# Order of the last steps of two spectral mixers and the first steps of the experts behind them

**Profile.** How to read it: one execution, slowest core, us unless ns; L and a number is a source line. 1 busy time by engine, 2 the same in 40 slices (tenths; PEclk the granted TensorE clock), 3 DMA queues, 4 the chain that set the end, 5 groups by cost and what they waited for, 6 DMA issues and landing times.

```text
span 815.9 us, 28108 instructions
## 1 busy us (share of the span) xinstructions
PE 741.5 (91%) x10887; PEld 605.4 (74%) x10887; DVE 557.3 (68%) x1570; ACT 447.7 (55%) x817; POOL 561.4 (69%) x889
## 2 busy tenths in 40 slices
PE   3897777899899999999987999999899989999996
PEld 2666656677588888878865788888778876888886
DVE  6787677887666666778773466667977763666654
ACT  3674655576555454487863645554545646454541
POOL 5675545454578878887753687888677675888764
PEclk9897798899999999999998999999988999999999
DMA  6710000021221011000020111110000020211130
GB/s 151 155 14 18 1 1 2 3 51 50 61 60 32 29 30 31 3 1 1 1 50 29 31 31 32 44 44 2 2 2 1 1 58 3 59 32 29 29 90 21
DMA packets 39514, 26.24 MB, mean 32 GB/s; under 512 B 27499, under 2 KB 32348, under 8 KB 39412
## 3 DMA queue, kind: packets, MB, share of 16 engines
q1 hardware_dynamic: 38444, 24.46, 11.9%
q10 hardware_dynamic: 968, 0.38, 0.2%
HBM read 7.92 MB, written 1.57 MB: 12 GB/s over the span
## 4 chain that ended last, share of the span: by engine, by line
PE 68%; DVE 11%; POOL 9%; issue 6%; ACT 4%; POOLq 0%; DVEq 0%; ACTq 0%
PE PS L1821 22%; PE PS L1793 9%; PE PS L1794 8%; PE PS L1797 4%; PE PS L1503 3%; PE PS L1910 2%; PE PS L1897 2%; PE PS L1565 2%; POOL rs L501 2%; PE PS L1921 2%; PE PS L1930 2%; POOL H L560 2%; PE PS L1940 1%; PE PS L1616 1%; DVE X L1296 1%
## 5 line engine op out<-in xcount | busy, mean ns | idle before, releaser
L774 ACT ACTIVATE H<-PS,B 128x512 f32<-128x512 f32 x288 | 175.3, 689 | 162.1 <-PE PS L1797 162.1
L1821 PEld LDWEIGHTS PS<-M,H 128*64 128x64 f32 x4608 | 192.4, 137 | 21.9 <-issue 12.8
L1821 PE MATMUL PS<-M,H 128*64 128x96 f32 x4608 | 205.4, 248 | 1.9 <-DVE X L1296 1.9
L1296 DVE SCALAR_TENSOR_TENSOR X<-PS,G,X 128x96 f32<-128x96 f32 (+1 forms) x384 | 121.7, 318 | 124.5 <-PE PS L1821 113.8
L497 POOL TENSOR_TENSOR XN<-X,mean 128x384 f32<-128x384 f32 x56 | 47.1, 842 | 48.2 <-PE PS L1503 48.0
L487 POOL TENSOR_TENSOR msum<-stats 128x4 f32<-128x4 f32 (+1 forms) x61 | 16.7, 274 | 92.2 <-DVE stats L965 78.8
L1793 PE MATMUL PS<-XH,M1h 128*128 128x512 f32 x192 | 77.8, 405 | 0.0
L1794 PE MATMUL PS<-FHL,M1l 128*128 128x512 f32 x192 | 76.0, 396 | 0.0
L523 POOL TENSOR_TENSOR PF<-G,B 128x1536 f32<-128x1536 f32 x24 | 66.2, 2757 | 10.2 <-DVE G L1287 10.2
L531 POOL TENSOR_TENSOR ex<-euler,dl 128x16 f32<-128x16 f32 x24 | 69.8, 2910 | 0.4 <-DVE dl L1260 0.2
L501 POOL TENSOR_TENSOR rs<-ve,half 128x4 f32<-128x4 f32 (+1 forms) x61 | 65.7, 1077 | 4.8
(11 more groups left out here) (253 smaller groups left out, 1657.0 us busy)
## 6 DMA issues: line engine op xcount, KB each, us to landing
FHL<-XH SPq DMA_DIRECT2D x36, 192.0 KB, 2.5
FHL<-XL SPq DMA_DIRECT2D x36, 64.0 KB, 2.1
X<-XH SPq DMA_DIRECT2D x12, 192.0 KB, 2.5
raw<-L_ffn_w SPq DMA_DIRECT2D x3, 576.0 KB, 5.1
M<-L_ffn_w SPq DMA_DIRECT2D x3, 576.0 KB, 4.9
XH<-XL SPq DMA_DIRECT2D x24, 64.0 KB, 1.9
out<-X SPq DMA_DIRECT2D x8, 192.0 KB, 2.5
X<-x SPq DMA_DIRECT2D x3, 384.0 KB, 6.7
```

The lines of the kernel that those rows point to most:

```text
L774: act.activation(H[p][:, c, :], bank(UB[c]), ACT.Gelu, bias=B1[e][:, c:c + 1]).then_inc(gelu_a, 1)
L1296: ins = dve.scalar_tensor_tensor(xt(g, t), bank(4 + t % 2)[:, e * C:(e + 1) * C], G[:, t, e:e + 1], xt(g, t), ALU.mult, ALU.add)
L1821: ins = pe.matmul(Y[rows, x * C:(x + 1) * C], H[p][:, j, t * P + rows.start:t * P + rows.stop], M2[e][:, j, :], start=c == 0, stop=c == CH ...
```

**Starting point.**

| | before |
|---|---|
| median of 3 runs | 819.59 us |
| the profiled execution's own time | 817.74 us |
| its span | 815.9 us |
| mean granted TensorE clock | 0.958 |
| TensorE matmuls busy | 741.5 us (91%) |
| VectorE busy | 557.3 us (68%) |
| GpSimd busy | 561.4 us (69%) |
| ScalarE busy | 447.7 us (55%) |
| chain that ended last | TensorE 68%, VectorE 11%, GpSimd 9%, issue 6%, ScalarE 4% |

**Computes.**

```python
# block 2: spectral mixer, then experts          (block 3 has the same order, other weights)
h = star_scale * relu(x @ w_pw1) ** 2 + star_bias
xf = rfft2(h)                                    # block-diagonal complex MLP on the spectrum
o1 = relu(xf * w1 + b1); o2 = softshrink(o1 * w2 + b2)
x = x + (irfft2(o2) + h) @ w_pw2                 # the last inverse transform of the mixer
# experts, 4 of them, the two best per token
t = layernorm(x)
scores = t @ gate_w + gate_b
masked = top2(softmax(scores)) / sum
y[e] = gelu(t @ w1[e] + b1[e]) @ w2[e] + b2[e]   # 96 -> 384 -> 96
x = x + sum_e masked[e] * y[e]
```

**Modification.** At the end of both mixers (`g == GROUPS`), TensorE runs the experts' first six chunks and the gate of group 0 in front of the last `mix_tokens`; in the first mixer the chunks stand ahead of `mix_channels` too and the gate behind it, in the second both stand behind `mix_channels`. ScalarE's copy of the gate's input (`whole_gate`) moves ahead of `mix_out`, in the first mixer with the first two GELUs; the other GELUs stay where they were. The last inverse transform goes into bank 4 instead of bank 3 or 2, so that the chunk in that bank waits for the addition of group 6 alone. Three waits are dropped or moved.

```diff
+        def id_bank(kc, g):
+            return 4 if isinstance(g, int) and g == GROUPS - 1 else IB[kc]
...
 (ScalarE)
             def moe(phase, k, e):
                 def body(g, p):
-                    if opening(g):
+                    if opening(g) and e == 0:
                         whole_gate(8 * k + 1, 1)
                     if has(g, 1):
-                        gelus(8 * e + g + 1, 1 - p, 0, 3)
+                        gelus(e, 8 * e + g + 1, 1 - p, 2 if opening(g) and e == 1 else 0, 3)
...
                 if has(g, 1):
                     mix_square(g)
+                if isinstance(g, int) and g == GROUPS:
+                    whole_gate(33, 1)
+                    gelus(1, 8, 0, 0, 2)
                 if has(g, -1):
                     mix_out(0, g - 1)
...
+                if isinstance(g, int) and g == GROUPS:
+                    whole_gate(49, 1)
                 if has(g, -1):
                     mix_out(1, g - 1)
...
 (VectorE)
-                dve.tensor_tensor(xg(g), xg(g), bank(IB[kc], GT * C), ALU.add).then_inc(upd, 1)
+                dve.tensor_tensor(xg(g), xg(g), bank(id_bank(kc, g), GT * C), ALU.add).then_inc(upd, 1)
...
 (TensorE)
+            def up(phase, k, e, busy, b, p, lo, hi, turned=None, copied=None):
+                for c in range(lo, hi):
+                    if isinstance(b, int) and b == 8 * e:
                         if c == busy:
-                            pe.wait_ge(xu[phase - 1], GROUPS)
+                            pe.wait_ge(xu[phase - 1], GROUPS if e == 0 else GROUPS - 1)
...
+            def first_ups(phase, k, e):
+
+                pe.wait_ge(row_d, 96 * (e + 1))
+                pe.wait_ge(lo_v, 8 * k + 1)
+                pe.wait_ge(low_d[0], 40 * (8 * e) + 80)
+                up(phase, k, e, IB[e - 1], 8 * e, 0, 0, 6)
...
-                    if has(g, 1):
+                    if has(g, 1) and not (opening(g) and e > 0):
                         pe.wait_ge(lo_v, m + 2)
                         pe.wait_ge(low_d[1 - p], 40 * (b + 1 - (1 - p)) + 80)
-                        up(b + 1, 1 - p, 0, 6)
+                        up(phase, k, e, busy, b + 1, 1 - p, 0, 6)
...
-                        gate(b + 1, 1 - p)
-                        up(b + 1, 1 - p, 6, CK, ...)
+                        if not (opening(g) and e > 0):
+                            gate(e, b + 1, 1 - p)
+                        up(phase, k, e, busy, b + 1, 1 - p, 6, CK, ...)
...
-                    o = bank(IB[kc], GT * C).rearrange("p (i k c) -> p k i c", i=2, k=2)[:, kk]
+                    o = bank(id_bank(kc, g), GT * C).rearrange("p (i k c) -> p k i c", i=2, k=2)[:, kk]
...
 (TensorE, mixer2)
+                if isinstance(g, int) and g == GROUPS:
+                    pe.wait_ge(z_a, 4 * GROUPS)
+                    pe.wait_ge(split_v, 14)
+                    first_ups(5, 4, 1)
                 if has(g, -1):
                     pe.wait_ge(fold_v, 2 * g)
                     ...
                     mix_channels(0, g - 1, p)
...
+                if isinstance(g, int) and g == GROUPS:
+                    gate(1, 8, 0)
                 if has(g, -1):
                     mix_tokens(0, g - 1)
...
-            pe.wait_ge(split_v, 14)
             moe(5, 4, 1, IB[0])
...
 (TensorE, mixer3, behind mix_channels)
+                if isinstance(g, int) and g == GROUPS:
+                    first_ups(7, 6, 2)
+                    gate(2, 16, 0)
                 if has(g, -1):
-                    if not has(g, 0):
-                        pe.wait_ge(xu[6], g - 1)
                     mix_tokens(1, g - 1)
```

More of the change, by code:

```diff
@@ L767, in _, with gelus @@
             attention(2, 1)
-            def moe(phase, k, e):
[L770 to L774, removed]
+            def gelus(e, b, p, lo, hi):
+                for c in GELUS[lo:hi]:
+                    act.wait_ge(up_pe, CK * b + c + 1)
+                    after(act, dn_pe, 4 * b - 4)
+                    act.activation(H[p][:, c, :], bank(UB[c]), ACT.Gelu, bias=B1[e][:, c:c + 1]).then_inc(gelu_a, 1)
+            def moe(phase, k, e):
                 def body(g, p):
-                    if opening(g):
+                    if opening(g) and e == 0:
                         whole_gate(8 * k + 1, 1)
                     if has(g, 1):
-                        gelus(8 * e + g + 1, 1 - p, 0, 3)
+                        gelus(e, 8 * e + g + 1, 1 - p, 2 if opening(g) and e == 1 else 0, 3)
                     if has(g, 2, 2, PREPS[phase]):
@@ L783, in body @@
                     if has(g, 1):
-                        gelus(8 * e + g + 1, 1 - p, 3, 4)
+                        gelus(e, 8 * e + g + 1, 1 - p, 3, 4)
                     if has(g, 2, 2):
@@ L787, in body @@
                     if has(g, 1):
-                        gelus(8 * e + g + 1, 1 - p, 4, CK)
+                        gelus(e, 8 * e + g + 1, 1 - p, 4, CK)
                     if closing(g, phase) and phase == 3:
@@ L1772, in _ @@
             attention(2, 1)
-            def moe(phase, k, e, busy):
[L1776 to L1779, removed]
-                                pe.wait_ge(xu[phase - 1], GROUPS)
[L1781 to L1807, removed]
@@ new lines, in up @@
+            def up(phase, k, e, busy, b, p, lo, hi, turned=None, copied=None):
+                for c in range(lo, hi):
+                    if isinstance(b, int) and b == 8 * e:
+                        if c == busy:
+                            pe.wait_ge(xu[phase - 1], GROUPS if e == 0 else GROUPS - 1)
+                        if c == 5:
+                            pe.wait_ge(lo_v, 8 * k + 2)
+                            pe.wait_ge(xv_a, 8 * e + 18)
+                    if c == 11 and turned is not None:
+                        pe.wait_ge(lo_v, turned)
+                        if copied is not None:
+                            pe.wait_ge(xv_a, copied)
+                        if phase == 5 and isinstance(b, int) and b - 8 * e + 1 >= GROUPS:
+                            pe.wait_ge(pool_v, b - 8 * e + 2 - GROUPS)
+                    after(pe, gelu_a, CK * b + (GELUS.index(c - 6) + 1 if c >= 6 else GELUS.index(c + 6) + 1 - CK))
+                    j, i = (x for x in range(3) if x != c % 3)
+                    cs = slice(c * P, (c + 1) * P)
+                    pe.matmul(bank(UB[c]), M1h[e][:, cs], XS[p][j], start=True, stop=False)
+                    pe.matmul(bank(UB[c]), M1l[e][:, cs], XS[p][i], start=False, stop=False)
+                for c in range(lo, hi):
+                    rows, cs = slice(c % 3 * 32, c % 3 * 32 + 32), slice(c * P, (c + 1) * P)
+                    pe.matmul(bank(UB[c]), M1h[e][rows, cs], XL[p][rows, :], start=False, stop=True).then_inc(up_pe, 1)
@@ new lines, in gate @@
+            def gate(e, b, p):
+                after(pe, gate_v, NGV * b - NGV + 1)
+                pe.wait_ge(xv_a, b + 17)
+                for t in range(GT):
+                    for rows in HALF:
+                        ins = pe.matmul(GP[rows, t * EXP:(t + 1) * EXP], XW[p][:, t * P + rows.start:t * P + rows.stop], GWr[e][0:C],
+                                        start=True, stop=True)
+                ins.then_inc(xt_used, 1)
+            def first_ups(phase, k, e):
[3 more added lines that the diff above has]
+                up(phase, k, e, IB[e - 1], 8 * e, 0, 0, 6)
@@ L1861, in body @@
                             pe.wait_ge(comb_v, 4 * b + 1)
-                        gate(b + 1, 1 - p)
-                        up(b + 1, 1 - p, 6, CK, m + 3 if has(g, 2, 2, PREPS[phase]) else None, b + 19 if has(g, 2, 2) else None)
+                        if not (opening(g) and e > 0):
+                            gate(e, b + 1, 1 - p)
+                        up(phase, k, e, busy, b + 1, 1 - p, 6, CK, m + 3 if has(g, 2, 2, PREPS[phase]) else None, b + 19 if has(g, 2, 2) else None)
                     if has(g, 0):
@@ L1868, in body @@
                         down(b, g, p, 3)
-                pe.wait_ge(row_d, 96 * (e + 1))
+                if e == 0:
+                    pe.wait_ge(row_d, 96)
                 moe_walk(pe, body)
```

**Forecast.** TensorE was taken to bound the experts but wait for a chain of other engines at each mixer's end. 819.6 - 8.2 - 1.8 = 809.6, plus 0.3 for slips, gave 809.9 us, range 807.0 to 814.0.

**Outcome.** The kernel now needs 1.2% less time.

| | before | after |
|---|---|---|
| median | 819.88 us (818.9 to 822.12, 4 runs) | 808.37 us (804.52 to 809.8, 4 runs) |
| ratio | | 0.9875, 95% interval 0.9838 to 0.9912 |
| the profiled execution's own time | 817.74 us | 808.80 us |
| its span | 815.9 us | 806.9 us |
| mean granted TensorE clock | 0.958 | 0.959 |

The kernel became 1.25% faster.

What follows compares the result with a forecast made beforehand.

Steps and rivals of the forecast that it cites:

- filled waits count in full behind a mixer: End of each mixer: chunks needing nothing from the last group fill TensorE's waits; the saving lasts, as experts are TensorE-full.
- 8.2 us at the first end: End of the first mixer: total gain forecast there, 6.2 + 3.2 - 1.2 = 8.2 us.
- 6.2 from waits and GELU pace: First mixer's end: TensorE waits of 3.35, 0.63 and 0.84 us plus 1.4 of GELU pacing, called 6.2 us.
- 3.2 from the clock: First mixer's end: slow channel product, inverse transform and first chunks after the wait, at mean clock 0.74, cost 3.2 us.
- 1.2 that comes back: First mixer's end: six chunks take about 3.7 us, over the wait; about 1.2 us returns as later starts and GELU pacing.
- The other 1.4: First mixer's end: chunks seven to eleven are paced by GELUs, about 0.28 us each, 1.4 us together.
- the place ahead of the output product matters: First mixer's end: the sum counts the 3.35 us wait before the last channel product as filled by chunks.
- 1.8 us at the second end: Second mixer's end: full clock, 0.73 us wait before the transform, chunks about 1.9 us earlier; gain about 1.8 us.
- the first combine's 5.33 us of room just suffice: Both ends: gate weights come later relative to TensorE; the first combine's 5.33 us of room is estimated to just suffice.
- the two GELUs ahead of the copy fit, and help: First mixer's end, ScalarE: two GELUs fit before the copy; no size of their own given.
- The way to no gain: Clock stays low, chunks delay the last channel product, the second end holds up the first combine; 819 us, within 0.5% 0.09.
- 0.3 for slips: Whole kernel: 0.3 us put on the summed 809.6 us for slips, giving 809.9.

**Why the prediction was right.**

The main cause of the 11.5 us between the medians (819.88 to 808.37) is that TensorE, which bounds the experts, no longer waits for the chain of other engines at the end of the first mixer, and no longer works at a low clock behind that wait. Both are read in TensorE's trace, over the stretch from the transposes of the last mixer group to those of the experts' first group: it went from 33.60 to 25.15 us, 5.58 us of it for the waits and the pace of the GELUs and 2.87 for the clock. The same stretch at the second mixer's end gave 2.09 us more, from 25.32 to 23.23. The groups of experts between the two ends took 110.88 us in both kernels, so nothing was given back.

- **That filled waits count in full behind a mixer.** Right. With only the first end changed the kernel took 810.14 us, with only the second 814.20, against 817.73 of before in the same comparison; the first end's stretch was 25.14 us alone and 25.15 with both. The second end's was 22.16 alone against 23.23 with both; three short waits of 1.09 us together are missing in that trace, which would explain the difference but was not tried again.
- **8.2 us at the first end: 6.2 from waits and GELU pace, 3.2 from the clock, less 1.2 that comes back.** Measured 8.45, close partly by luck, since two terms were wrong and cancel. The clock's term is right to 0.3: twelve products that nobody reads, put into the wait of the kernel before, brought the output product from 2.54 to 1.54 us and the inverse transform from 2.93 to 1.57, and the stretch from 33.60 to 30.73, 2.87 us less. The waits alone, 3.35, 0.63 and 0.84 us, are 4.82 of the 6.2. The other 1.4 was to be chunks seven to eleven paced by GELUs at 0.28 each; the second six chunks took 3.43 us before and take 2.99 after, so it was 0.44. Against that, hardly any of the 1.2 came back: of the three waits 0.22 us is left, ahead of the inverse transform, and the second six chunks run unpaced. 5.0 us net were forecast for waits and pace, 5.58 measured. Read from the starts of instructions, against the kernel before with idle products, it is 3.68 us ahead of the output product, 0.81 ahead of the inverse transform, 0.66 ahead of chunk six and 0.44 of pace, 5.59 together; the idle times that the trace lists are a little shorter, as they are counted from modelled ends of matmuls.
- **That the place ahead of the output product matters.** It was taken as given in the sum, and it holds. With the chunks behind that product the stretch is 30.32 us instead of 25.15: the wait of 3.36 us and about 1.6 us of low clock are back. With idle products in that wait it is 28.73.
- **1.8 us at the second end.** Measured 2.09. The clock is at 1.00 there, so only waits are gained: 0.73 us for the copy, 0.85 for a GELU ahead of chunk six, and the pace of the chunks behind it. The second six chunks were expected to wait a little still; they take 3.08 us there, 0.1 more than unpaced.
- **That the first combine's 5.33 us of room just suffice.** Right in effect, and close. After the change the combine waits for the gate's weights, not for TensorE, and starts 0.88 us behind the transposes of the experts' first group, where 0.19 was possible. With VectorE's statistics ahead of the last addition the weights are there 3.8 us before the combine starts and the stretches stay as they are (25.16 and 23.26 us), so TensorE was not held up. With the second six chunks done in two passes of three, which takes a further 0.7 us from TensorE's way, and without that step, the next group took 0.98 us longer.
- **That the two GELUs ahead of the copy fit, and help.** They fit; left out, the stretch is 0.31 us longer.
- **The way to no gain.** None of it came: the clock was 1.00 through the filled stretch, and the combine at the second end, also behind its weights now, held nothing up.
- **809.9 us.** The median is 1.5 us lower. The two ends add up to 10.5 us, where the forecast had 10.0 less 0.3 for slips. No run ties the remaining difference to the change. In parts without an edit the clock is low for other lengths from one execution to the next: the second mixer up to its last group took 76.09 us before, 74.03 after, and 73.00 in the kernel before with only the transform's bank changed.

The bank of the last transform is worth nothing by itself (33.59 and 25.31 us). It lets the fourth chunk at the first end and the third at the second start before the last addition.

**What to carry to other kernels.**

Where a stage bound by one engine follows one bound by a chain, look for that engine's work that needs nothing of the chain's last link, and put it ahead of the longest wait, not just ahead of the last step: here the place ahead of the output product instead of behind it was worth 5.2 of 8.45 us. A wait of TensorE can have two prices, the time and the slow work behind it; products put into the wait whose results nobody reads measure the second by itself (2.87 us beside a wait of 3.35). When such a change lands, look which engine has lost its room: moving VectorE's statistics ahead of the last addition was worth nothing after this change, and decided whether the next 0.7 us per end was a gain or a loss. And read the price of a pace from the starts of single instructions: the pace of the GELUs was put at 1.4 us here and was 0.44.

**What the runs showed of the hardware that was not expected.**

- The granted clock behind the same wait was 0.50 for 6.8 us where short work with waits followed, in three traces, and for 3.4 us where the six chunks followed the output product at once, in two, at waits of 3.35 and 3.36 us. Why it rose sooner was not tested. The two runs with the chunks behind the output product agree to 0.01 us in the stretch.
- Twelve products of 128 by 512 too many in a wait of TensorE made a kernel faster: median 812.70 against 817.73 us, of which 2.87 us is shown by the stretch.
- The first eight groups of the kernel, from the first transposes to the ninth, took 109.7 to 116.5 us over the traces with no edit in them. A difference of 2 us between kernels is better read in the trace, stretch by stretch, than in the totals.
